# Graph attention layer on 8 cores: one load of wqkv and xT ahead of the adjacency, the key bias row by row, new orders of steps

### What does this kernel compute?

```python
# h: 4096 x 256, adj: 4096 x 4096 int32 (about 2 ones in a row), 8 heads of 32, hidden width 1024
mask = adj + eye(n)
q, k, v = h @ Wq.T + bq, h @ Wk.T + bk, h @ Wv.T + bv      # split into heads
scores = einsum('nhd,mhd->hnm', q, k) / sqrt(32)
attn = softmax(where(mask == 0, -1e9, scores))
ctx = einsum('hnm,mhd->nhd', attn, v)
h1 = layer_norm(h + ctx @ Wo.T + bo)
h2 = layer_norm(h1 + relu(h1 @ W1.T + b1) @ W2.T + b2)
```

### What does the change do?

wqkv is loaded in one transfer, and it and xT go ahead of all adjacency. The folding of bk into wqkv is gone: GpSimd multiplies each q row by bk (`q_bk`) and VectorE sums it by head (`bk_score`). `spread`, `listing`, `placed`, `nmx` and `rows_of` become float32r, so that `list`, `back` and `mxe` are one-pass products; the identity product of `mxe` is replaced by an addition on VectorE (`less_rest`) ahead of the exponential, and its result moves from the ring of PSUM banks to the small bank. All lists of steps are new.

```diff
 TENSOR_STEPS = steps("""
-    qk_over:0 tail_over:0 turn:0.0 own_kv:0 own_q:0 own_kv:1 prefix:0 own_q:1 own_kv:2 list:0 qx:0 own_q:2 turn:0.1
-    turn:1.0 own_kv:3 spread_T:0 own_q:3 prefix:1 spread_T:1 list:1 near_v:0.0 near_k:0.0 turn:1.1 turn:0.2 near_k:0.1
-    rest_kv:0 near_v:0.1 turn:1.2 turn:2.1 near_k:1.0 back:0 rest_kv:1 turn:2.0 prefix:2 qx:1 mxe:0 turn:3.0
-    near_k:1.1 ctx:0 near_v:1.0 list:2 near_v:1.1 near_k:2.0 near_k:2.1 ctxT:0 back:1 qx:2 wo:0 mxe:1 turn:2.2
-    spread_T:2 prefix:3 rest_kv:2 list:3 turn:3.1 qx:3 spread_T:3 ctx:1 near_k:3.0 back:2 near_k:3.1 near_v:2.0 mxe:2
-    h1T:0 turn:3.2 near_v:2.1 ctxT:1 ff1:0.0 wo:1 ff1:0.1 rest_kv:3 ctx:2 ff2:0 ctxT:2 back:3 h1T:1 near_v:3.0 wo:2
-    mxe:3 ff1:1.0 ff1:1.1 ctx:3 near_v:3.1 h1T:2 ff2:1 ctxT:3 ff1:2.0 wo:3 ff1:2.1 h1T:3 flags:0 ff2:2 ff1:3.0 ff1:3.1
-    ff2:3
+    qk_over:0 tail_over:0 own_kv:0 own_q:0 own_kv:1 own_q:1 own_kv:2 prefix:0 own_q:2 turn:0.0 qx:0 list:0 own_kv:3
+    own_q:3 spread_T:0 near_v:0.0 near_k:0.0 turn:1.0 turn:0.1 near_k:0.1 turn:0.2 prefix:1 list:1 turn:2.0 rest_kv:0
+    qx:1 near_k:1.0 near_v:0.1 turn:1.1 spread_T:1 back:0 near_k:1.1 turn:2.1 mxe:0 prefix:2 near_k:2.0 turn:1.2
+    near_k:2.1 rest_kv:1 near_v:1.0 turn:3.0 spread_T:2 list:2 ctx:0 turn:3.1 near_k:3.0 near_v:1.1 ctxT:0 back:1 qx:2
+    wo:0 mxe:1 turn:2.2 near_k:3.1 rest_kv:2 prefix:3 near_v:2.0 h1T:0 spread_T:3 list:3 ctx:1 ff1:0.0 qx:3 back:2
+    near_v:2.1 ctxT:1 ff1:0.1 turn:3.2 mxe:2 wo:1 rest_kv:3 ctx:2 ff2:0 ctxT:2 back:3 h1T:1 near_v:3.0 wo:2 ff1:1.0
+    mxe:3 ff1:1.1 h1T:2 near_v:3.1 ctx:3 ff2:1 ctxT:3 ff1:2.0 wo:3 ff1:2.1 flags:0 h1T:3 ff2:2 ff1:3.0 ff1:3.1 ff2:3
 """)
 SCALAR_STEPS = steps("""
-    q_bias:0 tail:0 own:0 turn:0.0 own:1 qx:0 square:2.0 turn:0.1 own:2 turn:1.0 own:3 spread_T:0 square:2.1
-    spread_T:1 turn:1.1 turn:0.2 square:1.1 rest_kv:0 turn:1.2 turn:2.1 square:3.0 exp_near:0 rest_kv:1 turn:2.0 qx:1
-    mxe:0 turn:3.0 square:3.1 square:0.1 ctxT:0 qx:2 mxe:1 turn:2.2 spread_T:2 rest_kv:2 turn:3.1 exp_near:1 qx:3
-    square:1.0 root1:0 spread_T:3 mxe:2 h1T:0 turn:3.2 ctxT:1 exp_near:2 ff1:0.0 root1:1 ff1:0.1 rest_kv:3 square:0.0
-    ctxT:2 h1T:1 exp_near:3 mxe:3 root1:2 ff1:1.0 ff1:1.1 h1T:2 ctxT:3 ff1:2.0 root1:3 ff1:2.1 h1T:3 root2:0 root2:1
-    ff1:3.0 ff1:3.1 root2:2 root2:3
+    tail:0 qk:0 own:0 own:1 turn:0.0 own:2 qx:0 square:0.1 spread_T:0 own:3 turn:1.0 turn:0.1 turn:0.2 turn:2.0
+    rest_kv:0 qx:1 square:0.0 turn:1.1 square:2.1 exp_rest:0 exp_near:0 spread_T:1 turn:2.1 turn:1.2 rest_kv:1
+    turn:3.0 spread_T:2 turn:3.1 square:2.0 ctxT:0 qx:2 exp_near:1 turn:2.2 root1:0 rest_kv:2 exp_rest:1 h1T:0
+    spread_T:3 ff1:0.0 qx:3 ctxT:1 exp_near:2 ff1:0.1 turn:3.2 exp_rest:2 square:3.0 rest_kv:3 root1:1 square:1.0
+    ctxT:2 exp_near:3 h1T:1 root1:2 exp_rest:3 ff1:1.0 ff1:1.1 root2:0 h1T:2 square:3.1 ctxT:3 square:1.1 ff1:2.0
+    root1:3 ff1:2.1 h1T:3 ff1:3.0 ff1:3.1 root2:1 root2:2 root2:3
 """)
 VECTOR_STEPS = steps("""
-    find:0.0 find:0.1 fold:0 near_key:0 rest_keys:0 find:1.0 pairs:0 find:1.1 near_key:1 index:0 rest_keys:1 find:2.0
-    pairs:1 find:2.1 index:1 near_key:2 find:3.0 near_prod:0 near_score:0 rest_score:0 place:0 rest_keys:2 max:0
-    less:0 find:3.1 weigh_rest:0 weigh_near:0 pairs:2 near_prod:1 near_key:3 index:2 ctxn:0 rest_score:1 place:1
-    near_score:1 max:1 rest_keys:3 near_prod:2 weigh_rest:1 pairs:3 norm1:0 less:1 index:3 rest_score:2 place:2
-    weigh_near:1 near_score:2 max:2 nh:0 ctxn:1 less:2 near_prod:3 weigh_rest:2 near_score:3 norm1:1 weigh_near:2
-    ctxn:2 rest_score:3 place:3 flags:0 nh:1 norm2:0 max:3 norm1:2 less:3 nh:2 weigh_rest:3 weigh_near:3 ctxn:3
-    norm2:1 norm1:3 nh:3 flags2:0 norm2:2 norm2:3 norm2b:3
+    find:0.0 find:0.1 near_key:0 rest_keys:0 find:1.0 bk_score:0 pairs:0 find:1.1 index:0 find:2.0 near_key:1 find:2.1
+    rest_keys:1 bk_score:1 near_key:2 pairs:1 near_prod:0 index:1 near_score:0 find:3.0 rest_score:0 place:0
+    rest_keys:2 max:0 near_prod:1 less_rest:0 less:0 find:3.1 near_key:3 weigh_near:0 bk_score:2 pairs:2 weigh_rest:0
+    rest_score:1 near_prod:2 index:2 ctxn:0 place:1 near_score:1 max:1 less:1 norm1:0 less_rest:1 rest_keys:3
+    weigh_near:1 nh:0 pairs:3 weigh_rest:1 rest_score:2 index:3 bk_score:3 place:2 ctxn:1 near_score:2 max:2 less:2
+    near_prod:3 less_rest:2 weigh_near:2 norm1:1 weigh_rest:2 ctxn:2 rest_score:3 place:3 nh:1 near_score:3 max:3
+    less:3 norm2:0 norm1:2 less_rest:3 nh:2 weigh_rest:3 weigh_near:3 ctxn:3 norm2:1 norm1:3 flags:0 nh:3 norm2:2
+    norm2:3 norm2b:3 flags2:0
 """)
 GPSIMD_STEPS = steps("""
-    near:0.0 q_add:0 near:0.1 near:1.0 own:0 near:1.1 rest:0 q_add:1 near:2.0 rest:1 near:2.1 rest_prod:0 bias_b2:0
-    q_add:2 near:3.0 own:1 weigh_own:0 add_rows:0 rest_prod:1 q_add:3 rest:2 bias_x:0 own:2 near:3.1 rest_prod:2
-    rest:3 weigh_own:1 add_rows:1 residual:0 own:3 bias_x:1 bias_x:2 weigh_own:2 add_rows:2 rest_prod:3 weigh_own:3
-    residual:1 bias_x:3 add_rows:3 residual:2 affine:0 affine:1 residual:3 affine:2
+    near:0.0 q_add:0 q_bk:0 near:1.0 near:0.1 rest:0 q_add:1 near:2.0 near:1.1 q_bk:1 own:0 q_add:2 bias_x:0 bias_x:1
+    bias_b2:0 own:1 q_bk:2 own:2 rest_prod:0 near:2.1 rest:1 near:3.0 near:3.1 rest_prod:1 weigh_own:0 add_rows:0
+    rest:2 bias_x:2 q_add:3 q_bk:3 weigh_own:1 rest_prod:2 add_rows:1 rest:3 residual:0 weigh_own:2 add_rows:2 own:3
+    rest_prod:3 residual:1 residual:2 weigh_own:3 add_rows:3 affine:0 bias_x:3 residual:3 affine:1 affine:2
 """)
 LOADS = steps("""
-    adj:0.0 adj:0.1 wq:0 wkv:0 xT:0 adj:1.0 adj:1.1 adj:2.0 adj:2.1 wo:0 x_own:0 adj:3.0 adj:3.1 w1:0 w2:0
+    wqkv:0 xT:0 adj:0.0 adj:0.1 adj:1.0 adj:1.1 adj:2.0 adj:2.1 wo:0 x_own:0 adj:3.0 adj:3.1 w1:0 w2:0
 """)
...
-        wqkv = sb("wqkv", [P, KD, 3 * D + H])
+        wqkv = sb("wqkv", [P, KD, 3 * D])
-        q_bias = sb("q_bias", [P, QW])
+        qk_b = sb("qk_b", [P, 2 * D])
-        listing = sb("listing", [P, T, 2 * REST])
+        listing = sb("listing", [P, T, 2 * REST], F32R)
...
         rest_kv = sb("rest_kv", [P, 2, 2 * D])
         rest_prod = sb("rest_prod", [P, D])
         scr = sb("scr", [P, 2, H])
-        placed = sb("placed", [P, REST, H])
-        nmx = sb("nmx", [P, H])
+        placed = sb("placed", [P, REST, H], F32R)
+        nmx = sb("nmx", [P, H], F32R)
         less = sb("less", [P, 3, H])
+        rest_less = sb("rest_less", [P, H])
+        qbk = sb("qbk", [P, D])
         rden = sb("rden", [P, H])
-        spread = sb("spread", [P, 2, P])
-        rows_of = sb("rows_of", [P, 2, P])
+        spread = sb("spread", [P, 2, P], F32R)
+        rows_of = sb("rows_of", [P, 2, P], F32R)
 
         ctxn = sb("ctxn", [P, D])
         ctxT = sb("ctxT", [P, KD, P])
...
         ring_done = sem("ring_done"); ring_read = sem("ring_read")
         near_k_done = sem("near_k_done"); near_v_done = sem("near_v_done"); rest_prod_ready = sem("rest_prod_ready")
         near_k_read = sem("near_k_read"); rest_scored = sem("rest_scored"); placed_ready = sem("placed_ready"); back_done = sem("back_done")
-        mx_ready = sem("mx_ready"); less_ready = sem("less_ready"); list_read = sem("list_read"); score_read = sem("score_read")
+        mx_ready = sem("mx_ready"); less_ready = sem("less_ready"); list_read = sem("list_read"); score_read = sem("score_read"); mxe_done = sem("mxe_done"); rest_less_ready = sem("rest_less_ready"); rest_exp = sem("rest_exp")
         near_exp = sem("near_exp"); near_weighed = sem("near_weighed"); rest_weighed = sem("rest_weighed")
         row_sum = sem("row_sum"); ctx_done = sem("ctx_done"); ctx_ready = sem("ctx_ready"); ao_done = sem("ao_done"); xr_ready = sem("xr_ready"); y_ready = sem("y_ready")
         var1_ready = sem("var1_ready"); rstd1_ready = sem("rstd1_ready"); nh_ready = sem("nh_ready"); res_ready = sem("res_ready")
...
             return [s for s in [("ctxT", v), ("wo", v), ("norm1", v), ("root1", v), ("nh", v), ("residual", v), ("h1T", v)] +
                     [("ff1", v, i) for i in range(HU)] + [("ff2", v), ("norm2", v), ("root2", v), ("affine", v), ("norm2b", v)] if s[0] in names]
 
-        in_ring = ("spread_T", "qx", "turn", "rest_kv", "mxe", "ctxT", "h1T", "ff1")
+        in_ring = ("spread_T", "qx", "turn", "rest_kv", "ctxT", "h1T", "ff1")
         ring_steps = [s for s in TENSOR_STEPS + [s for t in range(T) for s in after_context(t, in_ring)] if s[0] in in_ring]
 
-        small_steps = [s for s in TENSOR_STEPS if s[0] in ("prefix", "list", "back", "flags")]
+        small_steps = [s for s in TENSOR_STEPS if s[0] in ("prefix", "list", "back", "mxe", "flags")]
 
         def ring(*s):
 
...
                 sp.dma_start(adjb[:, i * UW:i * UW + HALF], adj[t * P:(t + 1) * P, b * HALF:(b + 1) * HALF]).then_inc(adj_in[i], 16)
 
-            def load_wq(_):
-                sp.dma_start(wqkv[:, :, 0:D], wqkvT[:, :, 0:D]).then_inc(wq_in, 16)
-
-            def load_wkv(_):
```

(131 more changed lines are left out.)

4 lines of the change are left out of this document (1 added, 3 removed).

### Where does the old version spend its time?

The page is one execution under the profiler, slowest core; times in us unless marked ns, Lnnn a source line. Parts: engine busy times, 40 slices in busy tenths (PEclk is TensorE's granted clock), DMA queues, the critical chain, the costliest instruction groups (busy, mean ns, idle before and its releaser), DMA issues.

```text
span 122.9 us, 1586 instructions; the slowest of 8 cores (120.0 to 122.9 us)
## 1 busy us (share of the span) xinstructions
PE 93.0 (76%) x434; PEld 67.8 (55%) x434; DVE 69.4 (56%) x214; ACT 52.9 (43%) x135; POOL 44.6 (36%) x65
## 2 busy tenths in 40 slices
PE   0669104999506969858998979999999999899900
PEld 0332002466303458344885557996899889699700
DVE  2017985308880068989988979962774273321060
ACT  3103100033705078665873383658436524955610
POOL 4001200018273001892479067926008450076220
PEclk9999999999995599999999999999999999999998
DMA  3999999999999940201002101000000000002011
GB/s 54 298 252 289 339 292 345 355 333 314 327 327 331 299 197 8 81 12 40 0 3 43 43 3 45 0 5 0 0 0 0 5 0 0 0 6 79 11 43 56
DMA packets 4113, 14.86 MB, mean 121 GB/s; under 512 B 642, under 2 KB 1922, under 8 KB 2820
## 3 DMA queue, kind: packets, MB, share of 16 engines
q1 hardware_dynamic: 3376, 13.11, 32.3%
...
## 4 chain that ended last, share of the span: by engine, by line
PE 42%; DVE 19%; DMA 16%; issue 14%; ACT 2%; POOL 2%; SPq 0%; DVEq 0%; POOLq 0%
PE ps L1079 11%; PE ps L1066 10%; DMA adjb<-in_adj 9%; DMA work<-in_x,raw 7%; PE ps L1011 4%; DVE raw L658 4%; PE ps L1049 3%; PE ps L940 3%; PE ps L1004 2%; DVE ps L722 2%; PE ps L983 1%; DVE work L716 1%; DVE wv L765 1%; DVE placed L742 1%; PE ps L949 1%
## 5 line engine op out<-in xcount | busy, mean ns | idle before, releaser
L658 DVE FIND_INDEX8 raw<-ones,adjb 128x8 uint32<-128x2056 int32 x8 | 18.4, 2294 | 0.0
L983 PE MATMUL ps<-ident,work 128*128 128x128 f32 x24 | 5.6, 326 | 14.5 <-DMA work<-in_x,raw 8.5
L494 ACT ACTIVATE work<-adjb 128x2048 uint8<-128x2048 int32 x8 | 15.3, 1918 | 0.1
L1066 PE MATMUL ps<-h1T,w 128*128 128x128 f32 x128 | 15.3, 276 | 0.0
L1066 PEld LDWEIGHTS ps<-h1T,w 128*128 128x128 f32 x128 | 15.0, 192 | 0.2
L983 PEld LDWEIGHTS ps<-ident,work 128*128 128x128 f32 x24 | 3.0, 163 | 18.4 <-DMA work<-in_x,raw 10.5
L940 PE MATMUL ps<-wqkv,xTs 128*128 128x512 f32 x16 | 11.2, 838 | 0.0
L504 ACT COPY QB<-ps 128x264 f32<-128x264 f32 x4 | 1.5, 380 | 19.1 <-PE ps L949 17.3
L698 DVE TENSOR_SCALAR work<-ps,cnt 128x128 f32<-128x128 f32 x4 | 1.6, 412 | 13.1 <-PE ps L958 13.1
L378 POOL DMA_INDIRECT work<-in_x,idx x4 | 4.1, 1017 | 12.0 <-DVE idx L710 11.1
L1004 PE MATMUL ps<-wqkv,work 128*128 128x256 f32 x32 | 8.4, 384 | 0.0
...
## 6 DMA issues: line engine op xcount, KB each, us to landing
...
```

What stands on the lines that cost most here:

```text
L494: nc.scalar.activation(junk, adjb[:, i * UW:i * UW + HALF], ACT.Square, accum_out=sq[:, i:i + 1]).then_inc(squared, 1)
L658: nc.vector.max_index(raw[:, t, b * FOUND:(b + 1) * FOUND], ones8[:, :], adjb[:, i * UW:(i + 1) * UW]).then_inc(found, 1)
L983: ins = nc.tensor.transpose(dst[:, c * P:(c + 1) * P], xg[:, t, k, c * P:(c + 1) * P], ident[:, :])
L1066: ins = nc.tensor.matmul(dst[:, j * P:(j + 1) * P], w1[:, k, c * P:(c + 1) * P], h1T[:, k, :], start=(k == 0), stop=(k == KD - 1))
```

### How fast was the old version?

| | before |
|---|---|
| time, median of 3 runs | 124.85 us (124.71 to 125.16) |
| the profiled execution's own time | 124.63 us |
| its span on the slowest core (others from 120.0) | 122.9 us |
| TensorE (PE) busy | 93.0 us, 76% |
| VectorE (DVE) busy | 69.4 us, 56% |
| ScalarE (ACT) busy | 52.9 us, 43% |
| GpSimd (POOL) busy | 44.6 us, 36% |
| moved by DMA | 14.86 MB, mean 121 GB/s |

### What was predicted before the run?

TensorE's step order, not arithmetic, was taken to bound the kernel until about 55 us. Return at about 41 us, 59 us work less one or two, 4 us stalls and 6.2 us tail were put at 110.5 us; plus 1.9, 112.5 us (107.5 to 119).

### Did it help?

The kernel now needs 3.0% less time.

| | before | after |
|---|---|---|
| time, median of 4 runs each | 125.0 us (124.71 to 125.64) | 121.5 us (121.09 to 123.29) |
| ratio to before, 95% interval | | 0.970 (0.964 to 0.976) |
| the profiled execution's own time / slowest span | 124.63 / 122.9 us | 121.09 / 119.4 us |
| first pair matrix (`spread` of tile 0 written, its last step on VectorE), median of the 8 cores | 26.5 us | 24.8 us |
| return of tile 0 (first product of `back`), median of the 8 cores | 53.0 us | 48.8 us |

The change is faster by 3.0%, under a third of the 12.5 us that were forecast.

The account below looks back on a forecast made before the run.

Parts of the forecast that it names:

- The direction: Whole kernel: the change makes it faster by over 0.5%, chance 0.92.
- the order in which TensorE takes its steps: Until about 55 us: this order, not arithmetic, binds; TensorE stands 7.50 us before the first gathered turn, own products queued behind.
- the size of that lead: Return of rest scores for tile 0: about 41 us instead of 54.78 us, a lead of 13.8 us.
- the return at about 41 us: Tile 0's rest scores: the return waits for the find of tile 3's first half and comes at about 41 us.
- find of tile 3's first half: Ahead of tile 0's return: this find, near 38 us, is what the return waits for.
- 9 us were taken: Early gathers, inside the load phase: 9 us each; the first rest gather lands near 36 us.
- 59 us of TensorE work: Behind tile 0's return: the same 59 us as before, less a microsecond or two for one-pass products.
- 4 us of stalls: Behind tile 0's return: some 4 us of stalls for tile 3's gathers and the new hops.
- tail of 6.2 us: End of the kernel: normalisation and store take 6.2 us, as before.
- The 1.9 us above the span: Outside the span: 1.9 us, as before, added to a span of about 110.5 us.
- The strongest rival: Every tile: 9 us gathers and added VectorE and GpSimd hops stall TensorE, ending about 126 us; slower overall given 0.05.
- The load order: Start: wqkv and xT (about 4 us) load first; own products fill 13 to 28 us, later adjacency halves land unchanged.

### Why was the prediction wrong?

**The direction was right, and why.** The prediction held that the kernel lost its time in the first 55 us to the order in which TensorE takes its steps, own products and the first prefix standing behind a gather. The main cause of the measured 3.0% is that: the new orders of the engines. With the changed code under the old orders the kernel took 127.24 us (ratio to before 1.023), with the new orders 123.12 us (0.988), and with the loads of wqkv and xT moved to the front as well 121.5 us (0.970). Which of the many moved steps carries it is known for one only. Moving nothing but the first turn (the transpose of the first gathered rows) behind most of the own products in the kernel before gave 123.29 us (0.990). The old code under the new orders was not run. In the medians of the eight cores the first return of rest scores came at 48.8 us instead of 53.0.

**The failed step was the size of that lead.** The prediction had the return at about 41 us, after a find of tile 3's first half at about 38; on the slowest core it came at 47.93 us, after a find at 44.05 us. A lead of 13.8 us was forecast; 6.9 us came on the slowest core and 4.2 us in the medians. The span was 8.9 us longer than the 110.5 us predicted, and this step is 6.9 us of it. The runs showed three things in its place.

- The gather of tile 0's packed rows took about 11 us (issued at 28.89, at TensorE at 39.95 us) where 9 us were taken and the rows were to land near 36 us. All the early gathers run beside the loads at 300 GB/s; one issued at 47.05 us, with the loads nearly over (101 GB/s from 47 to 51 us), took 3.76 us:

```profile
47.05 3.76 DMA work<-in_x,near_idx
```

  The Trainium skill, "DMA: Bandwidth & Descriptors", section "Queues, rings and completion order", says that each DMA engine takes turns between the queues that have work for it; the longer gathers beside the loads agree with that. The loads may not be all of it: the first gather, alone but for the loads, reached TensorE 7.9 us after its issue (16.81 to 24.70 us), while the four that were issued between 26.25 and 32.53 us, one close behind the other, took 10 to 11.6 us. How much the gathers delay each other was not run by itself.
- The prediction named nothing that would hold the find. It waited for VectorE's list: the second pair matrix needs a prefix that stood on TensorE behind that same gather (3.46 us of idle time on VectorE). The fault that the change removed for the first gather was still there for a later one, and the prediction did not look for it in the new lists.
- The prediction had no term for the clock. In both kernels the granted clock falls to 0.50 (1.2 GHz) for a stretch of this stage; its mean from 20 to 44 us was 0.79 to 0.86 on the eight cores before and 0.77 to 0.85 after. What changed is the product that it meets. Before, it was the last own K/V product (3.12 to 3.62 us), and tile 0's packed product took 1.88 us on all eight cores; in the changed kernel the packed product, one of the last steps ahead of the return, took 2.99 to 3.62 us on all eight. The Trainium skill, "TensorE: Matmul & The Clock Gate", section "What's actually happening", says that the gate goes by how busy the engine has lately been; 36 filling transposes in the waits brought the clock from 20 to 44 us up from 0.80 to 0.93 on the slowest core, which agrees.

**Two legs ended together, so no one of these was the cause alone.** The legs are the chain over VectorE's find and the chain over TensorE's packed product; the return needs both. On the slowest core the rest scores waited for the find's end at 46.34 us and for the packed product's leg at 46.9 us. With the waits filled, the product took 1.88 us on the slowest core and the return still came at 47.98 us (median of the cores 47.4, 1.4 us earlier). With the prefix moved ahead of the gather, the find came at 41.02 us and the return at 49.08 us (median 48.3, 0.5 us earlier), and the time stayed (ratio 0.974 against 0.970). With both edits at once the return came at 43.9 to 46.3 us on the three cores that had full clock for the packed product (43.90, 46.28, 45.84 us), 2.7 to 4.0 us earlier than on the same cores of the changed kernel, and at 48.5 to 51.5 us on the five that had not; the kernel took 122.04 us. A kernel in which all cores keep the clock was not found, so what the shorter legs are worth in time is open.

**From the return on the work was sized rightly, but the sum was added wrongly.** The prediction took 59 us of TensorE work, less one or two, and 4 us of stalls, so 61 to 62 us. It was 61.1 us in the median core, against 61.9 before, and 62.6 us on the slowest. With the return at 41 us and a tail of 6.2 us these terms give 108.2 to 109.2 us and not the 110.5 us that the prediction wrote; by its own terms it missed the span by 10.2 to 11.2 us, and the slip hid a part of it. The 1.9 us above the span, too, is 1.7 us in the profiled execution of the kernel before (124.63 and 122.9 us) and of the one after. The strongest rival, a lead given back tile by tile through the added hops until 126 us, resembles what the changed code did under the old orders (127.24 us, 63.4 us from the return to the last addition); with the new orders that stretch is 61.1 us.

**The tail was mis-sized.** It was taken as 6.2 us, as before; it was 8.9 us on the slowest core. The new VectorE list finishes the flag for the dense branch last, and every engine reads it on its way out. With that step put ahead of the last normalisations the kernel took 119.77 us (ratio 0.959), and SyncE's final wait for TensorE went from 3.1 to 0.2 us. The change gave back 1.1% there (1.5 of the 2.5 us by which the median tail grew), which was to be read in the diff; the rest of the tail's growth was not separated.

**The load order** was not worth its earlier start. With the adjacency first again the own products start 5.6 us later, and yet the medians of the return and of the last addition do not move; what takes it up was not followed. What it brings is a slowest core nearer to the others (last addition 110.49 instead of 112.32 us), about 1.8% of the time.
